# An eight-core vision block: the class row turned ahead of an output projection, the experts in three groups, the class row's down sum split between GpSimd and ScalarE

## The chip, the cores and the metric

The kernel runs on all eight cores of one Trainium2 chip. Each core computes four of the 32 images and holds its own copy of the weights; no core waits for another. The metric is device microseconds of the slowest core. Within a core five engines run side by side, each in its own program order, and wait for each other through semaphores: TensorE (PE; its weight loads are the row PEld), VectorE (DVE), ScalarE (ACT), GpSimd (POOL), and SyncE (SP), which issues the large loads and the stores.

## The reference, cut to what matters

One image gives 64 patches of 768 values and a class token. All arithmetic is float32, 192 features a token.

```python
h = concat([cls_tok, patches @ W_proj.T + b_proj])          # 65 tokens an image
h = h + attention(layernorm(h))                             # 12 heads of 64, causal, W_O
x2 = layernorm(h)
scores = sigmoid(x2 @ gate_weight.T)                        # 8 experts in 4 groups
# keep 2 groups by their summed scores, of these the 2 best experts;
# cw = their scores / (sum + 1e-6), 0 for the other experts
hid[e] = silu(x2 @ w1[e].T) * (x2 @ w3[e].T)                # 128 wide
y = sum over e of cw[e] * (hid[e] @ w2[e].T)
z = (silu(x2 @ sw1.T) * (x2 @ sw3.T)) @ sw2.T               # shared expert
h = h + y + z
```

## The kernel before

A core has 256 patch tokens in two tiles of 128, and four class tokens. Under the causal mask a class token attends to itself alone and starts the same in every image, so the class row is computed once: `c_h1`, normalised to `c_xn2`, is carried as one column (`CLS`, number 128) beside the 256 patch columns.

Each engine's program is one block in which the calls stand in the order in which the engine runs them; nothing reorders it. The parts that the change touches:

- **Attention's end.** `attend(1)` (line 450) makes tile 1's heads; ScalarE and VectorE copy them out (`z`, lines 663 and 790); `project(1)` (line 467) multiplies by W_O. VectorE's `keep_h1` then adds and takes mean and deviation, GpSimd the power (line 222), VectorE normalises into `xn2` (lines 752, 753).
- **Turning.** `turn_tile(t, ...)` (line 321) turns a normalised tile into columns, features 0 to 127 in one bank and the other 64, held twice, in a second. The class row is turned beside tile 0 in both banks (line 585). ScalarE copies the first bank to `x2_a` (lines 711, 713), VectorE the second to `x2_d` (line 815). `x2_act` and `x2_dve` count these copies, `x2_turned` the turns.
- **The gate.** `gate_a(g)` and `gate_d(g)` (lines 480, 485) multiply by the gate weights, the first by 128 features, the second by the remaining 64; g is tile 0, tile 1, or 2 for the class column, spread over 128 columns by GpSimd (`cxb`). ScalarE's exp of all three (line 715, `gate_exp`) loads a table for silu behind it; VectorE's `route` ranks the experts in 16 steps (from line 837) and calls `product(0)` behind step 8 and `product(1)` behind step 15. `g_w` holds the weights.
- **The experts.** Expert 0 is the shared one. `FFN` lists eight units: unit 0 is experts 0 to 2 on tile 0 and the class column, unit 1 the same on tile 1, units 2 to 7 are experts 3 to 8 on all 257 columns. `hidden_a(n)` (line 503) multiplies by 128 features, with w1 into one bank of a pair and w3 into the other; `hidden_d(n)` (line 513) adds the remaining 64 features, w1 on the upper half of TensorE's rows and w3 on the lower half. Each float32 product is two passes in the profile. `silu_of(n)` (ScalarE, line 672) and `product(n)` (VectorE, line 857) follow; `f_prod` counts the products. The four pairs of banks go round, so `hidden_a(n)` from unit 4 on waits for product n - 4.
- **Down.** `down(c, t)` (line 526) multiplies expert c's `hid` by w2 for tile t; VectorE's `add_down` (lines 868, 871) weighs it and adds it to `y_out`. For the class row GpSimd multiplies w2 by the one column of `hid` times its weight (`hidc`, `ysum`, lines 286, 287), three experts at a time, sums the nine (lines 290 to 296) and signals `ysum_done`; `class_down` (line 532) then sums over partitions on TensorE, ahead of the last expert's two products.

On SP's queue stand the pixels (three pieces with the projection's weights for tile 0, two for tile 1), then the query and key weights in two halves of the heads (line 191, and line 193 behind a wait for the second pixel piece), then the rest.

Of the kernel before, what the change touches and what calls it, by code (L numbers as in the profile page):

```python
# [8 lines left out]
ALU = mybir.AluOpType  # L9
# [3 lines left out]
P = 128  # L13
# [6 lines left out]

def vit_tower(nc, first, second, rows, rows_b, w_qk, w_v, w_o, w_ffn, w_2, out):

# [4 lines left out]
    D = out.shape[1]  # L27
# [19 lines left out]
    with ExitStack() as ctx:  # L47
# [3 lines left out]
        def sem(name):  # L51
            return ctx.enter_context(nc.semaphore(name))
# [4 lines left out]
        def bank(n):  # L57
# [91 lines left out]
        gate_done, gate_exp, gate_step = (sem(n) for n in ("gate_done", "gate_exp", "gate_step"))  # L149
        f_done, f_silu, f_prod, ysum_done, y_done, y_added, yc_done, yc_kept = (sem(n) for n in (  # L150
            "f_done", "f_silu", "f_prod", "ysum_done", "y_done", "y_added", "yc_done", "yc_kept"))

# [31 lines left out]
        @block.sync  # L184
        def _(sp):
            for n in range(3):
                sp.dma_start(pix0[:, 2 * n:2 * n + 2, :], first[n]).then_inc(d_pix0[n], 16)
            for n in range(2):
                sp.dma_start(pix1[:, 3 * n:3 * n + 3, :], second[n]).then_inc(d_pix1[n], 16)

            sp.dma_start(wqk[:, 0, :], w_qk[0]).then_inc(d_qk[0], 16)
            sp.wait_ge(d_pix0[1], 16)
            sp.dma_start(wqk[:, 1, :], w_qk[1]).then_inc(d_qk[1], 16)
# [12 lines left out]
            sp.dma_start(out[IMG:IMG + P, :], y_out[:, 0, :]).then_inc(stored, 16)  # L206
            sp.wait_ge(y_added, NT * NE)
            sp.dma_start(out[IMG + P:IMG + 2 * P, :], y_out[:, 1, :]).then_inc(stored, 16)
            sp.wait_ge(stored, 48)

        @block.gpsimd
        def _(pool):
# [63 lines left out]


            pool.wait_ge(d_w2, 16)
            for c0, prod in ((0, 1), (3, 5), (6, 8)):
                c1 = c0 + 3  # L280
                pool.wait_ge(f_prod, prod)
                if c0 == 0:
                    nc.gpsimd.tensor_copy(hidc[:, 0:1], hid[:, 0:1, CLS])
                    pool.wait_ge(gate_step, NGS)
                r0 = max(c0, 1)
                step(nc.gpsimd.tensor_tensor(hidc[:, r0:c1], hid[:, r0:c1, CLS], g_w[:, 2, r0 - 1:c1 - 1], ALU.mult))
                step(nc.gpsimd.tensor_tensor(ysum[:, c0:c1], w2[:, c0:c1],
                                             hidc[:, c0:c1].unsqueeze(2).to_broadcast([P, 3, D]), ALU.mult))
                if c0 == 3:
                    step(nc.gpsimd.tensor_tensor(ysum[:, 0:3], ysum[:, 0:3], ysum[:, 3:6], ALU.add))  # L290
                    step(nc.gpsimd.tensor_tensor(ysum[:, 0], ysum[:, 0], ysum[:, 1], ALU.add))
                    step(nc.gpsimd.tensor_tensor(ysum[:, 0], ysum[:, 0], ysum[:, 2], ALU.add))
                elif c0 == 6:
                    step(nc.gpsimd.tensor_tensor(ysum[:, 6], ysum[:, 6], ysum[:, 7], ALU.add))
                    step(nc.gpsimd.tensor_tensor(ysum[:, 6], ysum[:, 6], ysum[:, 8], ALU.add))
                    nc.gpsimd.tensor_tensor(ysum[:, 0], ysum[:, 0], ysum[:, 6], ALU.add).then_inc(ysum_done, 1)

        @block.tensor
        def _(pe):
# [183 lines left out]
            def gate_d(g):  # L483
                d = x2_d[0:DR, tile_columns(g)] if g < 2 else cxb[0:DR, 1, :]
                mm = pe.matmul(bank(2)[:, g * NR:(g + 1) * NR], d, gate_w[0:DR, 1, :], start=False, stop=True,
                               skip_group_check=True)
                if g == 1:
                    mm.then_inc(gate_done, 1)
# [91 lines left out]
            attend(1)  # L580
            project(1)
            turn_tile(0, xn2, xn2_done, 0, x2_turned)
            pe.wait_ge(c_step, 11)
            for part in range(2):
                pe.transpose(bank(part)[:, P:P + IMG], c_xn2[:, part * P:(part + 1) * P], ident[0:IMG, 0:IMG]
                             ).then_inc(x2_turned, 1)
            pe.wait_ge(x2_act, 1)
            hidden_a(0)
            gate_a(0)
            gate_a(2)  # L590
            turn_tile(1, xn2, xn2_done, 4, x2_turned)
            pe.wait_ge(x2_dve, 1)
# [4 lines left out]
            gate_a(1)  # L597
            hidden_a(1)
            pe.wait_ge(x2_dve, 2)
            gate_d(1)  # L600
            hidden_d(1)
            for n in (2, 3, 4):
                hidden_a(n)
            for n in (2, 3, 4):
                hidden_d(n)
            for n in (5, 6, 7):
                hidden_a(n)
            for n in (5, 6, 7):
                hidden_d(n)
# [7 lines left out]
        def _(act):  # L617
# [387 lines left out]
```

## Time and profile before

| | |
|---|---|
| median of 3 runs | 65.92 us (65.86 to 66.25) |
| the profiled execution | 65.45 us |
| its span, slowest core (core 1) | 63.7 us |
| the other cores' spans | 62.5 to 63.4 us |
| PE busy | 58.9 us (93%) |
| DVE busy | 34.6 us (54%) |
| POOL busy | 23.2 us (36%) |
| ACT busy | 21.3 us (34%) |

The span runs from the core's first to its last instruction; the time adds what lies around it. A busy share is an average over the whole span and does not say which wait ends last in a stage. All times of the rows below are microseconds from the start of core 1's span.

### The profile page before, as it was taken

What the parts mean: (1) busy time and instruction counts of PE and PEld (TensorE: products, weight loads), DVE (VectorE), ACT (ScalarE), POOL (GpSimd) and SP (SyncE); (2) the same over time, 40 slices, a digit from 0 to 9 for tenths busy, and PEclk for the clock granted to TensorE, in tenths of its full rate; (3) what the DMA queues carried; (4) which work ended last, traced back from release to release, by engine and by line L of the source; (5) the groups of instructions that cost most, each with busy time, mean ns of one, the idle gap of its engine ahead of it and who ended that gap; (6) DMA issues with size and microseconds to landing.
All of it is one profiled execution on the core that took longest, in us unless ns stands there. A gap on an engine that the chain in (4) does not pass through costs nothing.

```text
span 63.7 us, 1488 instructions; the slowest of 8 cores (62.5 to 63.7 us)
## 1 busy us (share of the span) xinstructions
PE 58.9 (93%) x573; PEld 46.5 (73%) x573; DVE 34.6 (54%) x111; ACT 21.3 (34%) x61; POOL 23.2 (36%) x54
## 2 busy tenths in 40 slices
PE   5999999799999999999999798999999999999920
PEld 1359667699879897564698796899867787899900
DVE  0044104854165568589765937310598900999950
ACT  0700002226595495839390401010860702400000
POOL 5437003060001999940003031500001599988200
PEclk9999999999999999999999999999999999999999
DMA  0597999999999852000000000000000000000003
GB/s 0 168 258 196 267 295 285 301 342 321 336 364 305 320 213 80 4 0 5 10 0 0 5 0 0 0 10 0 0 0 0 0 0 0 0 5 0 0 20 106
DMA packets 2187, 6.71 MB, mean 105 GB/s; under 512 B 250, under 2 KB 772, under 8 KB 2180
## 3 DMA queue, kind: packets, MB, share of 16 engines
q1 hardware_dynamic: 2168, 6.61, 33.4%
q8 instruction: 4, 0.07, 0.4%
q14 instruction: 3, 0.02, 0.1%
q10 hardware_dynamic: 12, 0.00, 0.0%
HBM read 6.42 MB, written 0.20 MB: 104 GB/s over the span
## 4 chain that ended last, share of the span: by engine, by line
PE 61%; DMA 13%; DVE 10%; issue 6%; SPq 3%; ACT 2%; DVEq 1%
DMA pix<-second 13%; PE pair L503 11%; PE pair L467 7%; PE pair L355 5%; PE pair L338 5%; PE pair L513 5%; PE pair L366 4%; PE pair L346 4%; DVE y_out L871 4%; PE pair L321 4%; DVE hid L857 3%; PE pair L373 3%; PE pair L450 2%; PE pair L421 2%; PE pair L308 2%
## 5 line engine op out<-in xcount | busy, mean ns | idle before, releaser
L503 PE MATMUL pair<-x_a,wffn 128*128 128x257 f32 (+2 forms) x48 | 9.2, 338 | 0.4 <-ACT x_a L711 0.3
L503 PEld LDWEIGHTS pair<-x_a,wffn 128*128 128x128 f32 x48 | 7.1, 190 | 1.8 <-DVE hid L857 0.8
L526 PE MATMUL pair<-w,hid 128*128 128x192 f32 x36 | 6.3, 329 | 0.0
L222 POOL TENSOR_TENSOR mv<-mv,power 128x1 f32<-128x1 f32 x4 | 2.2, 550 | 10.8 <-DVE mv L747 10.8
L526 PEld LDWEIGHTS pair<-w,hid 128*128 128x128 f32 x36 | 5.8, 190 | 0.3 <-issue 0.3
L302 PE MATMUL pair<-const-bfloat16-1.0 128*128 128x512 bf16 x13 | 5.0, 551 | 0.8 <-PEq L994 0.8
L308 PEld LDWEIGHTS pair<-pix 128*128 128x128 f32 x24 | 4.5, 213 | 1.6 <-DMA pix<-first 1.1
L308 PE MATMUL pair<-pix 128*128 128x192 f32 x24 | 5.3, 363 | 0.1
L513 PE MATMUL pair<-x_d,wffn 64*128 64x257 f32 (+2 forms) x48 | 5.4, 344 | 0.0
L871 DVE SCALAR_TENSOR_TENSOR y_out<-pair,g_w,y_out 128x192 f32<-128x192 f32 x16 | 5.4, 408 | 0.0
L857 DVE TENSOR_TENSOR hid<-pair,silu 128x257 f32<-128x257 f32 (+2 forms) x8 | 3.5, 454 | 3.1 <-ACT silu L672 3.0
L636 ACT ACTIVATE q<-pair,wqk 128x128 f32<-128x128 f32 x12 | 3.5, 365 | 4.6 <-PE pair L357 4.6
L672 ACT ACTIVATE silu<-pair 128x257 f32<-128x257 f32 (+2 forms) x8 | 3.2, 406 | 5.3 <-PE pair L513 5.1
L513 PEld LDWEIGHTS pair<-x_d,wffn 64*128 64x128 f32 x48 | 4.0, 186 | 0.9 <-issue 0.7
L467 PE MATMUL pair<-wo,z 128*128 128x192 f32 x24 | 4.3, 329 | 0.4 <-ACT z L663 0.4
L467 PEld LDWEIGHTS pair<-wo,z 128*128 128x128 f32 x24 | 3.8, 190 | 0.5 <-ACT z L663 0.5
L338 PE MATMUL pair<-x_a,wqk 128*128 128x128 f32 x24 | 3.6, 286 | 0.3 <-ACT x_a L620 0.3
L222 POOL TENSOR_TENSOR c_mv<-c_mv,power 4x1 f32<-4x1 f32 x2 | 1.1, 540 | 7.8 <-DVE c_mv L731 7.8
L355 PE MATMUL pair<-x_d,wqk 64*128 64x128 f32 x24 | 3.7, 289 | 0.0
L357 PE MATMUL pair<-xs_d,wqk 64*128 64x128 f32 x24 | 3.7, 289 | 0.0
L302 PEld LDWEIGHTS pair<-const-bfloat16-1.0 128*128 128x128 bf16 x13 | 1.5, 126 | 3.0 <-issue 2.7
L770 DVE TENSOR_REDUCE smax<-pair 128x6 f32<-128x390 f32 x4 | 2.2, 561 | 2.5 <-PE pair L421 2.5
(140 smaller groups left out, 109.9 us busy)
## 6 DMA issues: line engine op xcount, KB each, us to landing
wffn<-w_ffn SPq DMA_DIRECT2D x3, 576.0 KB, 11.7
wqk<-w_qk SPq DMA_DIRECT2D x2, 588.0 KB, 8.5
pix<-first SPq DMA_DIRECT2D x3, 320.0 KB, 5.3
w<-w SPq DMA_DIRECT2D x1, 864.0 KB, 14.0
wv<-w_v SPq DMA_DIRECT2D x1, 576.0 KB, 8.6
wo<-w_o SPq DMA_DIRECT2D x1, 576.0 KB, 9.6
pix<-second SPq DMA_DIRECT2D x2, 192.0 KB, 7.5
out<-y_out SPq DMA_DIRECT2D x2, 96.0 KB
```

Source lines behind the costliest of these rows:

```text
L302: pe.matmul(dst[:, 0:columns], warm, nc.const_aps.tensor(1.0, [P, columns], BF16), start=True, stop=True)
L308: mm = pe.matmul(bank(t)[:, 0:D], x, pix0[:, c, 0:D], start=(t == 0 and c == 0), stop=(c == KC - 1))
L338: pe.matmul(bank(b)[:, j * P:(j + 1) * P], wqk[:, half, j * P:(j + 1) * P], x_a[:, t, :], start=(j == 0), stop=False, skip_group_check=True)
L355: pe.matmul(bank(b)[:, j * P:(j + 1) * P], wqk[0:DR, half, c], x_d[:, t, :], start=False, stop=True, skip_group_check=True)
L357: mm = pe.matmul(bank(b + 1)[:, j * P:(j + 1) * P], wqk[DR:P, half, c], xs_d[DR:P, t, :], start=False, stop=True, skip_group_check=True)
L467: mm = pe.matmul(bank(2 + t)[:, 0:D], z[:, j, t, :], wo[:, j, :], start=(j == 0), stop=(j == HP - 1))
L503: pe.matmul(bank(b + m)[:, i * width:(i + 1) * width], wffn[:, g, w:w + P], x2_a[:, x0:x0 + width], start=(i == 0), stop=False, skip_group ...
L513: mm = pe.matmul(bank(b + m)[:, i * width:(i + 1) * width], wffn[rows, g, w:w + P], x2_d[rows, x0:x0 + width], start=False, stop=True, ski ...
L526: mm = pe.matmul(down_bank(c, t)[:, 0:D], hid[:, c, tile_columns(t)], w2[:, c, :], start=True, stop=True)
L636: ins = nc.scalar.activation(q[:, jj, t * P:(t + 1) * P], bank(4 + 2 * (n % 2))[:, j * P:(j + 1) * P], ACT.Identity, bias=bq[:, jj:jj + 1])
L857: nc.vector.tensor_tensor(hid[:, c0:c0 + count, x0:x0 + width], bank(b + 1)[:, 0:count * width].rearrange("p (e c) -> p e c", c=width), si ...
L871: ins = nc.vector.scalar_tensor_tensor(out=y_out[:, t, :], in0=src, scalar=g_w[:, t, c - 1:c], in1=y_out[:, t, :], op0=ALU.mult, op1=ALU.add)
```

## The change

The expert units run in three groups (0; 1 to 3; 4 to 7) where there were four (0; 1; 2 to 4; 5 to 7): in each group all `hidden_a` come first and then all `hidden_d`. `gate_d(1)` stands behind `gate_a(1)` and multiplies 128 rows (the second half of `x2_d` meets zero weights) instead of 64. `turn_tile(1)` moves ahead of `gate_a(2)`. The class row is turned ahead of `project(1)`.

TensorE in the program of before, from tile 1's gate on (`pair` and its number are two PSUM banks, `x2_a` rows are `hidden_a`, `x2_d` rows `hidden_d`):

```order
L480 MATMUL pair1<-wqk,x2_a 128x8
L503 MATMUL pair0<-x2_a,wffn 128x128 x6
L485 MATMUL pair1<-wqk,x2_d 128x8
L513 MATMUL pair0<-x2_d,wffn 128x128 x6
L503 MATMUL pair2<-x2_a,wffn 128x257 x2
L503 MATMUL pair1<-x2_a,wffn 128x257 x2
L503 MATMUL pair3<-x2_a,wffn 128x257 x2
L513 MATMUL pair2<-x2_d,wffn 128x257 x2
L513 MATMUL pair1<-x2_d,wffn 128x257 x2
L513 MATMUL pair3<-x2_d,wffn 128x257 x2
L503 MATMUL pair0<-x2_a,wffn 128x257 x2
L503 MATMUL pair2<-x2_a,wffn 128x257 x2
```

And in the changed program, from the same place:

```order
L498 MATMUL pair1<-wqk,x2_a 128x8
L505 MATMUL pair1<-wqk,x2_d 128x8
L523 MATMUL pair0<-x2_a,wffn 128x128 x6
L523 MATMUL pair2<-x2_a,wffn 128x257 x2
L523 MATMUL pair1<-x2_a,wffn 128x257 x2
L533 MATMUL pair0<-x2_d,wffn 128x128 x6
L533 MATMUL pair2<-x2_d,wffn 128x257 x2
L533 MATMUL pair1<-x2_d,wffn 128x257 x2
L523 MATMUL pair3<-x2_a,wffn 128x257 x2
L523 MATMUL pair0<-x2_a,wffn 128x257 x2
L523 MATMUL pair2<-x2_a,wffn 128x257 x2
L523 MATMUL pair1<-x2_a,wffn 128x257 x2
```

The gate's second product now precedes unit 1, unit 1 shares its group with units 2 and 3, and the last group holds four units, on all four pairs.

TensorE around the output projection of tile 1, before (`pt,v` is `attend(1)`, `wo,z` is `project(1)`, `c_xn2` the class row):

```order
L450 MATMUL pair2<-pt,v 64x64 x12
L467 MATMUL pair1<-wo,z 128x192 x6
L321 MATMUL pair0<-ident,xn2 128x128 x2
L585 MATMUL pair0<-ident,c_xn2 128x4 x2
L503 MATMUL pair3<-x2_a,wffn 128x129 x6
L480 MATMUL pair1<-wqk,x2_a 128x8
L480 MATMUL pair1<-wqk,cxb 128x8
L321 MATMUL pair2<-ident,xn2 128x128 x2
```

And changed:

```order
L468 MATMUL pair2<-pt,v 64x64 x12
L604 MATMUL pair0<-ident,c_xn2 128x4 x2
L485 MATMUL pair1<-wo,z 128x192 x6
L337 MATMUL pair0<-ident,xn2 128x128 x2
L523 MATMUL pair3<-x2_a,wffn 128x129 x6
L498 MATMUL pair1<-wqk,x2_a 128x8
L337 MATMUL pair2<-ident,xn2 128x128 x2
L498 MATMUL pair1<-wqk,cxb 128x8
```

The class row's two turns moved from behind tile 0's to ahead of the projection, and tile 1's turns ahead of the class column's gate.

GpSimd's class row sum before, with what each instruction waits for:

```order
L286 TENSOR_TENSOR hidc<-hid,g_w 128x2 [waits gate_step]
L287 TENSOR_TENSOR ysum<-w,hidc 128x576 [waits pool_step]
L286 TENSOR_TENSOR hidc<-hid,g_w 128x3 [waits f_prod,pool_step]
L287 TENSOR_TENSOR ysum<-w,hidc 128x576 [waits pool_step]
L290 TENSOR_TENSOR ysum<-ysum 128x576 [waits pool_step]
L291 TENSOR_TENSOR ysum<-ysum 128x192 [waits pool_step]
L292 TENSOR_TENSOR ysum<-ysum 128x192 [waits pool_step]
L286 TENSOR_TENSOR hidc<-hid,g_w 128x3 [waits f_prod,pool_step]
L287 TENSOR_TENSOR ysum<-w,hidc 128x576 [waits pool_step]
L294 TENSOR_TENSOR ysum<-ysum 128x192 [waits pool_step]
L295 TENSOR_TENSOR ysum<-ysum 128x192 [waits pool_step]
L296 TENSOR_TENSOR ysum<-ysum 128x192 [waits pool_step]
```

And changed (`yc_rows` counts ScalarE's four multiplications, which stand behind its last silu):

```order
L283 TENSOR_TENSOR hidc<-hid,g_w 128x2 [waits f_prod,gate_step]
L286 TENSOR_TENSOR ysum<-w,hidc 128x576 [waits pool_step]
L283 TENSOR_TENSOR hidc<-hid,g_w 128x2 [waits f_prod,pool_step]
L286 TENSOR_TENSOR ysum<-w,hidc 128x384 [waits pool_step]
L290 TENSOR_TENSOR ysum<-ysum 128x384 [waits pool_step]
L290 TENSOR_TENSOR ysum<-ysum 128x192 [waits pool_step] x2
L283 TENSOR_TENSOR hidc<-hid,g_w 128x2 [waits f_prod,pool_step]
L290 TENSOR_TENSOR ysum<-ysum 128x192 [waits yc_rows]
L283 TENSOR_TENSOR hidc<-hid,g_w 128x2 [waits f_prod,pool_step]
L290 TENSOR_TENSOR ysum<-ysum 128x192
L290 TENSOR_TENSOR ysum<-ysum 128x192 [waits yc_rows,pool_step] x2
```

GpSimd multiplies five experts' rows instead of nine and adds the other four one at a time as ScalarE hands them over.

The diff of that, and of the load of the first half of the query and key weights, which becomes two transfers with a semaphore each:

```diff
-            sp.dma_start(wqk[:, 0, :], w_qk[0]).then_inc(d_qk[0], 16)
+            sp.dma_start(wqk[:, 0, 0:2 * HF], w_qk0_a).then_inc(d_qk[0], 16)
+            sp.dma_start(wqk[:, 0, 2 * HF:], w_qk0_d).then_inc(d_qk0_d, 16)
             sp.wait_ge(d_pix0[1], 16)
...
+            def class_hidden(c0, c1, prod):
+                pool.wait_ge(f_prod, prod)
+                return nc.gpsimd.tensor_tensor(hidc[:, c0:c1], hid[:, c0:c1, CLS], g_w[:, 2, c0 - 1:c1 - 1], ALU.mult)
...
+            step(class_hidden(1, 3, 1))
+            class_rows(0, 3)
+            step(class_hidden(3, 5, 4))
+            class_rows(3, 5)
+            step(add_rows(0, 3, 2))
+            step(add_rows(0, 1))
+            step(add_rows(0, 2))
+            class_hidden(5, 7, 6).then_inc(hidc_set, 1)
+            pool.wait_ge(yc_rows, 2)
+            step(add_rows(0, 5))
+            class_hidden(7, NE, 8).then_inc(hidc_set, 1)
+            step(add_rows(0, 6))
+            pool.wait_ge(yc_rows, 3)
+            step(add_rows(0, 7))
+            pool.wait_ge(yc_rows, 4)
+            add_rows(0, 8).then_inc(ysum_done, 1)
...
             def queries_and_keys_d(n):
...
+                if n == 0:
+                    pe.wait_ge(d_qk0_d, 16)
...
+            pe.wait_ge(pt_kept, 4)
             pe.wait_ge(c_step, 11)
...
             for n in range(8):
                 silu_of(n)
+            act.wait_ge(d_w2, 16)
+            for c in range(5, NE):
+                act.wait_ge(hidc_set, 1 if c < 7 else 2)
+                nc.scalar.activation(ysum[:, c], w2[:, c], ACT.Copy, scale=hidc[:, c:c + 1]).then_inc(yc_rows, 1)
```

## Rows read from the trace of the kernel before

**Rows 1.** Head of the page.

```profile
span 63.7 us, 1488 instructions; the slowest of 8 cores (62.5 to 63.7 us)
```

**Rows 2.** Chain of work that ended last, 35 to 64: start, length, what.

```profile
38.33 0.22 PE pair L321 x2
38.55 0.16 PE pair L585
38.74 0.28 ACT x_a L711
...
54.95 0.43 DVE hid L857
```

**Rows 3.** TensorE's weight loads in order of time: start, length, ..., [idle before <-releaser].

```profile
47.55 0.73 PEld L503 LDWEIGHTS pair<-x_a,wffn 128*128 128x128 f32 x4 [0.47 <-DVE hid L857]
```

**Rows 4.** TensorE's products in order of time, 42 to 60.

```profile
42.65 0.39 PE L480 MATMUL pair<-wqk,x_a 128*128 128x8 f32 x2
42.89 1.58 PE L503 MATMUL pair<-x_a,wffn 128*128 128x128 f32 x12
44.40 0.27 PE L485 MATMUL pair<-wqk,x_d 64*128 64x8 f32 x1
...
45.49 3.20 PE L503 MATMUL pair<-x_a,wffn 128*128 128x257 f32 x12
48.62 1.57 PE L513 MATMUL pair<-x_d,wffn 64*128 64x257 f32 x12
50.12 2.87 PE L503 MATMUL pair<-x_a,wffn 128*128 128x257 f32 x12
52.91 1.57 PE L513 MATMUL pair<-x_d,wffn 64*128 64x257 f32 x12
54.41 5.47 PE L526 MATMUL pair<-w,hid 128*128 128x192 f32 x32
59.72 0.49 PE L532 MATMUL pair<-ysum,ones 128*128 128x192 f32 x2
```

**Rows 5.** VectorE and TensorE in order of time, tile 1's turn.

```profile
40.45 0.34 DVE L753 TENSOR_SCALAR xn<-h,mv 128x128 f32<-128x128 f32 x1
...
41.34 0.39 PE L485 MATMUL pair<-wqk,x_d 64*128 64x8 f32 x2
```

**Rows 6.** ScalarE and VectorE in order of time, from the gate on.

```profile
45.03 1.28 ACT L717 ACT_TABLE_LOAD   x1
45.12 0.18 DVE L837 TENSOR_SCALAR g_sc<-g_t 128x24 f32<-128x24 f32 x1 [3.38 <-ACT g_t L715]
...
49.32 0.53 DVE L857 TENSOR_TENSOR hid<-pair,silu 128x384 f32<-128x384 f32 x1
...
53.66 1.25 ACT L672 ACTIVATE silu<-pair 128x257 f32<-128x257 f32 x3 [3.05 <-PE pair L513]
```

**Rows 7.** GpSimd in order of time, the class row's sum.

```profile
50.02 0.19 POOL L286 TENSOR_TENSOR hidc<-hid,g_w 128x2 f32<-128x2 f32 x1 [2.00 <-DVE g_w L851]
50.29 1.15 POOL L287 TENSOR_TENSOR ysum<-w,hidc 128x576 f32<-128x576 f32 x1
...
53.01 1.40 POOL L290 TENSOR_TENSOR ysum<-ysum 128x576 f32<-128x576 f32 x1
...
58.70 0.59 POOL L296 TENSOR_TENSOR ysum<-ysum 128x192 f32<-128x192 f32 x1
```

**Rows 8.** VectorE and TensorE's weight loads in order of time, ahead of tile 1's projection.

```profile
34.83 0.30 DVE L737 TENSOR_SCALAR c_xn<-c_h,c_mv 4x64 f32<-4x64 f32 x1
...
36.11 1.92 PEld L467 LDWEIGHTS pair<-wo,z 128*128 128x128 f32 x12 [0.46 <-ACT z L663]
```

**Rows 9.** Second half of the query and key weights: issue, landing time, first use.

```profile
6.50 0.33 SPq L193 DMA_DIRECT2D wqk<-w_qk  x1
...
DMA to landing us min/median/max: 7.9/7.9/7.9
...
14.97 0.75 PEld L338 LDWEIGHTS pair<-x_a,wqk 128*128 128x128 f32 x6
```

More of the change, by code:

```diff
@@ L18, with vit_tower @@
 SUM_EPS = 1e-06
-def vit_tower(nc, first, second, rows, rows_b, w_qk, w_v, w_o, w_ffn, w_2, out):
+def vit_tower(nc, first, second, rows, rows_b, w_qk0_a, w_qk0_d, w_qk1, w_v, w_o, w_ffn, w_2, out):
     D = out.shape[1]
@@ L130, in vit_tower @@
         d_qk = [sem(f"d_qk{n}") for n in range(2)]
+        d_qk0_d = sem("d_qk0_d")
         d_ffn = [sem(f"d_ffn{n}") for n in range(3)]
@@ L149, in vit_tower @@
         gate_done, gate_exp, gate_step = (sem(n) for n in ("gate_done", "gate_exp", "gate_step"))
-        f_done, f_silu, f_prod, ysum_done, y_done, y_added, yc_done, yc_kept = (sem(n) for n in (
-            "f_done", "f_silu", "f_prod", "ysum_done", "y_done", "y_added", "yc_done", "yc_kept"))
+        f_done, f_silu, f_prod, hidc_set, yc_rows, ysum_done, y_done, y_added, yc_done, yc_kept = (sem(n) for n in (
+            "f_done", "f_silu", "f_prod", "hidc_set", "yc_rows", "ysum_done", "y_done", "y_added", "yc_done", "yc_kept"))
         UNITS = [(0, 0), (0, 1), (1, 0), (1, 1)]
@@ L189, in _ @@
                 sp.dma_start(pix1[:, 3 * n:3 * n + 3, :], second[n]).then_inc(d_pix1[n], 16)
-            sp.dma_start(wqk[:, 0, :], w_qk[0]).then_inc(d_qk[0], 16)
+            sp.dma_start(wqk[:, 0, 0:2 * HF], w_qk0_a).then_inc(d_qk[0], 16)
+            sp.dma_start(wqk[:, 0, 2 * HF:], w_qk0_d).then_inc(d_qk0_d, 16)
             sp.wait_ge(d_pix0[1], 16)
-            sp.dma_start(wqk[:, 1, :], w_qk[1]).then_inc(d_qk[1], 16)
+            sp.dma_start(wqk[:, 1, :], w_qk1).then_inc(d_qk[1], 16)
             sp.wait_ge(d_pix0[2], 16)
@@ L242, in _ @@
             inverse_deviation(mv1[:, 1, 1:2], ln1[1], 3)
-            pool.wait_ge(d_qk[0], 16)
+            pool.wait_ge(d_qk0_d, 16)
             nc.gpsimd.tensor_copy(k[:, :, :, NQ], bk.unsqueeze(2).to_broadcast([P, HP, IMG])).then_inc(kcls_set, 1)
@@ L275, in _ @@
             nc.gpsimd.tensor_copy(cxb[:, 1, :], x2_d[:, CLS:CLS + 1].to_broadcast([P, P])).then_inc(cxb_done, 1)
-            pool.wait_ge(d_w2, 16)
[L279 to L296, printed above, removed]
@@ new lines, in class_hidden, with class_rows, add_rows @@
+            def class_hidden(c0, c1, prod):
+                pool.wait_ge(f_prod, prod)
+                return nc.gpsimd.tensor_tensor(hidc[:, c0:c1], hid[:, c0:c1, CLS], g_w[:, 2, c0 - 1:c1 - 1], ALU.mult)
+            def class_rows(c0, c1):
+                step(nc.gpsimd.tensor_tensor(ysum[:, c0:c1], w2[:, c0:c1],
+                                             hidc[:, c0:c1].unsqueeze(2).to_broadcast([P, c1 - c0, D]), ALU.mult))
+            def add_rows(to, c, count=1):
+                return nc.gpsimd.tensor_tensor(ysum[:, to:to + count], ysum[:, to:to + count], ysum[:, c:c + count],
+                                               ALU.add)
@@ new lines, in _ @@
+            pool.wait_ge(d_w2, 16)
+            pool.wait_ge(f_prod, 1)
+            nc.gpsimd.tensor_copy(hidc[:, 0:1], hid[:, 0:1, CLS])
+            pool.wait_ge(gate_step, NGS)
+            step(class_hidden(1, 3, 1))
[7 more added lines that the diff above has]
+            pool.wait_ge(yc_rows, 2)
@@ L483, in gate_d @@
             def gate_d(g):
-                d = x2_d[0:DR, tile_columns(g)] if g < 2 else cxb[0:DR, 1, :]
-                mm = pe.matmul(bank(2)[:, g * NR:(g + 1) * NR], d, gate_w[0:DR, 1, :], start=False, stop=True,
+                rows = P if g == 1 else DR
+                d = x2_d[0:rows, tile_columns(g)] if g < 2 else cxb[0:rows, 1, :]
+                mm = pe.matmul(bank(2)[:, g * NR:(g + 1) * NR], d, gate_w[0:rows, 1, :], start=False, stop=True,
                                skip_group_check=True)
@@ L580, in _ @@
             attend(1)
-            project(1)
-            turn_tile(0, xn2, xn2_done, 0, x2_turned)
+            pe.wait_ge(pt_kept, 4)
             pe.wait_ge(c_step, 11)
@@ L586, in _ @@
                              ).then_inc(x2_turned, 1)
+            project(1)
+            turn_tile(0, xn2, xn2_done, 0, x2_turned)
             pe.wait_ge(x2_act, 1)
@@ L589, in _ @@
             gate_a(0)
+            turn_tile(1, xn2, xn2_done, 4, x2_turned)
             gate_a(2)
-            turn_tile(1, xn2, xn2_done, 4, x2_turned)
             pe.wait_ge(x2_dve, 1)
@@ L597, in _ @@
             gate_a(1)
-            hidden_a(1)
             pe.wait_ge(x2_dve, 2)
             gate_d(1)
-            hidden_d(1)
-            for n in (2, 3, 4):
+            for n in (1, 2, 3):
                 hidden_a(n)
-            for n in (2, 3, 4):
+            for n in (1, 2, 3):
                 hidden_d(n)
-            for n in (5, 6, 7):
+            for n in (4, 5, 6, 7):
                 hidden_a(n)
-            for n in (5, 6, 7):
+            for n in (4, 5, 6, 7):
                 hidden_d(n)
@@ L979 @@
                            np.broadcast_to(np.asarray(L0_ffn_gate_bias), (128, 8))], 1)
+    qk0 = np.concatenate([both(w_q[:, :half], w_k[:, :half]), b_heads], 1)
     arrays = {
@@ L984 @@
         "rows_b": np.stack([np.asarray(L0_tok_b_proj), np.asarray(L0_attn_b_O)]),
-        "w_qk": np.stack([np.concatenate([both(w_q[:, :half], w_k[:, :half]), b_heads], 1),
-                          np.concatenate([both(w_q[:, half:], w_k[:, half:]), gate], 1)]),
+        "w_qk0_a": qk0[:, :2 * half],
+        "w_qk0_d": qk0[:, 2 * half:],
+        "w_qk1": np.concatenate([both(w_q[:, half:], w_k[:, half:]), gate], 1),
         "w_v": both(w_v[:, :half], w_v[:, half:]),
```

## The prediction

> **What bounds the kernel now.** I read four views, in this order. The first was the head of the page: the slowest core spans 63.7 us, and the eight lie between 62.5 and 63.7 [rows 1]. The reader is to see that a time here is the time of one core. The second was the chain of work that ended last. From 36 us to the experts' last run it is TensorE's, with two places where another engine ends last. One is the turning of tile 0, where ScalarE's copy of 129 columns waits for both turns of tile 0 and one of the class row, though it reads only the first half of each [rows 2]. The other is a wait of 0.47 us in the middle of the experts [rows 3]. The third was TensorE in order of time [rows 4], where each stretch of the experts is a run of one kind: `hidden_a` on all 128 rows of the array (line 503) or `hidden_d` on its two halves (line 513). The fourth was the other engines around these waits, since whoever frees a bank or finishes the class row sets what TensorE may do next [rows 5 to 9].
>
> What a pass costs, and what a change of kind costs, follows from two rows. Twelve `hidden_a` passes of 257 columns reach from 50.12 to 52.91, 2.79 us. The four passes that were held up reach from 47.55 to 48.62, 1.07 us. Each stretch holds one change of kind, so eight passes cost 1.72 us, one costs 0.215 us, and the change of kind (the late start of the first pass and of the first pass behind the run) costs 2.79 - 12 x 0.215 = 0.21 us. The `hidden_d` runs agree: 48.62 to 50.12 is 1.50 us for six pairs of passes, 6 x 0.215 + 0.21 [rows 3, 4].
>
> From the last run's end at 54.41 the order is fixed: VectorE's last product ends at 54.95 + 0.43 = 55.38, then 18 down products go against 18 adds, with the class row's sum between (line 532) [rows 2, 4]. TensorE's 32 passes from 54.41 to 59.72 are 0.166 us apart without a hole, so what comes earlier at 54.41 comes earlier at the end, as long as the class row's sum is there.
>
> **The change part by part.**
>
> *The runs.* Before, tile 0, tile 1, units 2 to 4 and units 5 to 7 make four groups, each with an `a` run and a `d` run; afterwards there are three. Two runs fall away: 2 x 0.21 = **0.42 us**, all on TensorE's path [rows 4].
>
> *The wait at 47.55.* `hidden_a(4)` waits there for the first product [rows 3]. Units 2 to 4 took from 45.49 to 48.62, 3.13 us; the same twelve passes without a wait took 2.79 [rows 4]. The difference, **0.34 us**, goes if unit 4 no longer has to wait. Whether it does is worked out from the routing, next.
>
> *The gate ahead of unit 1.* `gate_d(1)` moves from the head of `hidden_d(1)` to a place right behind `gate_a(1)`, and on 128 rows, so it changes no kind. There it costs what `gate_a(1)` costs, 42.65 to 42.89, 0.24 us. Where it stood, gate and six pairs took 44.40 to 45.49, 1.09 us; six pairs of 128 columns are 6 x 0.11 = 0.66 (the `a` run of twelve, 42.89 to 44.40, gives 0.11 each beside its change of kind), and 0.21 is the change, so the gate took 0.22. Net **0**, between -0.05 and +0.05 [rows 4]. By the Trainium skill, "TensorEngine Tiling (Array Packing)", Instruction Overhead, a product of few columns costs about 60 columns' time; at the 215 ns per 257 columns of the rows two passes would be an estimated 0.10 us and the sum 0.12 us larger; the row of 0.24 decides against it here.
>
> What this move buys is time for others. The last gate matmul stands at 42.84 instead of 44.40, so ScalarE's table load (45.03, 1.28 us) and VectorE's routing (from 45.12) start 1.6 us earlier [rows 4, 6]. TensorE then goes: unit 1 from 43.1, 1.4 us; units 2 and 3, 8 x 0.215; the `d` run from 46.3, 0.66 + 4 x 0.215 + 0.21; so unit 4 starts at 48.0 and unit 5 at 49.0. The first product, awaited until 47.55, is there by 46.0. Unit 5 needs the second, step 15 of the routing: it ended at 49.32 + 0.53 = 49.85, less 1.6 is 48.25. It also needs `silu(1)`, whose input now comes out of the `d` run at 47.2; silu 0.42, product 0.53 and two hand-overs of 0.04 give 48.25 as well. So there is cover of 0.75 us. Products 3 and 4 follow 0.45 apart, for units that start 0.86 apart.
>
> *The class row's turn.* Its two turns leave 38.55 (0.16 us) and are put ahead of `project(1)`; ScalarE's copy then waits for one turn of tile 0 instead of two and one more: 0.11 + 0.16 = 0.27 us earlier, and so does `hidden_a(0)` [rows 2]. But what follows is `turn_tile(1)`, and its second half is normalised only at 40.45 + 0.34 = 40.79, which hangs on `project(1)` through VectorE and GpSimd and not on the turns. From 40.79: hand-over 0.05, turn 0.11, `gate_a(2)` 0.24, change of kind 0.10, so `gate_d(0)` at 41.29 where it stood at 41.34 [rows 5]. Of the 0.27 only **0.05 us** is kept, between 0 and 0.10. The new place is in a pause: TensorE's weight loads sit idle for 0.46 us until 36.11, and the row that is turned is ready at 34.83 + 0.30 = 35.13 [rows 8]. Two changes of kind at 0.20 with 0.08 for the turns take 0.48: it just fits. Without that cover the change of kind lies on the path, 0 to +0.2 us; I take 0, since the pause is as long as the need, and keep 0.2 for the range.
>
> *The class row's sum.* GpSimd's part is hidden now, by little: it ends at 58.70 + 0.59 = 59.29, and line 532 runs at 59.72 [rows 4, 7]. TensorE will want it 0.81 earlier, at 58.9. Left as it was, its second third would wait for product 5, which now comes fourth from last: 55.38 - 0.81 - 3 x 0.43 = 53.3; from the end of its first third to its last add it took 51.44 to 59.29, 7.85 us [rows 2, 7], so it would end at 61.1 and cost 2.2 us. Regrouped, it starts at 50.02 - 1.6 or just behind product 2, 48.5; rows for three experts 1.15, two experts between 0.59 and 1.15, the double add between 0.59 and 1.40, two adds of 0.59, three small ones of 0.19, and 0.08 between each, at most 6.0 us in all: ready by 54.5. ScalarE's `silu(7)` ends at 53.66 + 1.25 - 0.81 = 54.10; its multiplications of 192 columns cost at most what a silu of 257 does, 0.42 each, so two are there at 54.95. Add 0.67, small product 0.27 and three more adds of 0.67 end at **57.9**, 1.0 us ahead of need [rows 6, 7]. So it costs nothing, and its cover is that 1.0 us.
>
> *The split load.* One more transfer on SP's queue, 0.33 us of issuing, ahead of a wait for the second pixel piece, which holds the next issue until 6.50 anyway [rows 9]. The first use of these weights also waits for ScalarE's x_a, so I take an earlier first half at 0, between -0.1 and +0.1.
>
> **Sum.** 0.42 + 0.34 + 0.05 + 0 = 0.81 us. The profiled execution took 65.45 us, of which 63.7 is the span; it would take 64.64. It lay 0.47 below the median of the three runs, 65.92, so the forecast for a median is 65.92 - 0.81 = **65.1**.
>
> **The rivals.**
>
> *The wait moves into the group of four.* Four units now hold all four pairs of banks, and `hidden_a(5)` to `(7)` wait for products 2 to 4. If the routing does not gain its 1.6 us, product 2 stays at 49.85, unit 5 waits 0.85 and starts anew for 0.1, and the time is 65.1 + 0.95 = 66.05, above the time before. It decides once product 2 ends after 49.0; with half the gain of the routing the wait is 0.05 and the time 65.3. Middle: 65.5. For it speaks the present wait, of just this sort [rows 3]; against it that the gate's last matmul is put 1.6 us earlier and nothing stands between.
>
> *The turn doesn't fit.* The change of kind ahead of `project(1)` is paid on the path, 0.1 to 0.2 us: 65.3.
>
> *The class row becomes last.* Were each hand-over between ScalarE and GpSimd 0.4 us longer (four lie behind one another), the sum would end at 59.5 and the time be 65.7; it decides from 58.9. Against it: 1.0 us of cover worked out with the dearest rows.
>
> *Slower: the split load delays the arrivals.* Transfers share the core's queues, and two smaller pieces may move worse than one. The second half of the weights is issued at 6.50 and lands 7.9 us later, at 14.4; its first use is at 14.97 [rows 9], so 0.57 us is hidden and the rest costs its full length. Pixels have no cover: the eight cores differ by 1.2 us in span under one program [rows 1], so arrivals may move that much, and the time would be 65.1 + 1.2 = 66.3. It is slower than before from a delay of 0.81 us. By the Trainium skill, "DMA: Bandwidth & Descriptors", Anatomy of one DMA, a transfer has about 2.0 us that do not depend on its size (stated for GpSimd's path); put one behind the other, that would be an estimated 2.0 - 0.57 = 1.4 us of waiting, 66.6. Against both: the pixels are issued ahead of the split piece, and the bytes are the same.
>
> **How the numbers follow.** Forecast 65.1, chance 0.62, of which 0.10 lies where sizes come out small and the gain stays under 1%. The wait moves, 65.5: 0.12. The turn doesn't fit, 65.3: 0.09. The class row last, 65.7: 0.04. Arrivals late, 66.3 in the middle: 0.08, half of it slower by over 1%. A larger gain than the sum, 64.7: 0.05. One per cent, 0.66 us, is about what a measurement of this kernel can tell from no change: the three runs before spread over 0.6%. Faster by over 1%: 0.52 + 0.05 = 0.57; within 1%: 0.10 + 0.12 + 0.09 + 0.04 + 0.04 = 0.39; slower: 0.04. The range reaches from 64.8 (the forecast with 0.3 us less, near what the runs differ by) to 65.8 (the wait moved with most of its price), and leaves out the late arrivals.
>
> **What would show it.** In the changed kernel's rows: no idle weight load ahead of the fourth expert unit; `a` passes of units 4 to 7 in one run of 16 x 0.215 + 0.21 = 3.65 us; the gate's exp 1.6 us earlier; ScalarE's x_a copy 0.27 earlier after `project(1)`, yet `gate_d(0)` only 0.05 earlier; the last GpSimd add some 0.9 us ahead of the class row's product; from the first query product to the last add a stretch 0.81 us shorter. A wait on a product in the run of units 4 to 7, an idle ahead of the class row's product, or a longer stretch up to the first query product would make the forecast wrong.

## The result and the profile after

The changed kernel takes 64.92 us (median of 20 runs, 64.45 to 65.4), the kernel before 65.81 (20 runs beside them, 65.26 to 67.2). The medians differ by 0.89 us; the ratio, 0.9875 (interval 0.985 to 0.99), makes it 0.82 us, between 0.66 and 0.99. Slow runs, over 1.5% above a kernel's fastest, are left out of the ratios, as one of 73.51 us with one load below. The time is inside the range of the forecast; of the 0.18 us between 64.92 and 65.1, 0.11 is that the kernel before came out at 65.81 here and not at 65.92.

A time contains the wait for the pixels, and that varies: the first query product starts between 10.95 and 13.11 us after the span's start, by core and run. So I compare a **stretch**: from the start of the first query product to the end of VectorE's last add, median of the eight cores. Its ends before and after, TensorE's and VectorE's rows in order of time (columns as in [rows 4]), first before:

```profile
12.42 0.91 PE L338 MATMUL pair<-x_a,wqk 128*128 128x128 f32 x6 [0.34 <-ACT x_a L620]
...
60.63 0.72 DVE L871 SCALAR_TENSOR_TENSOR y_out<-pair,g_w,y_out 128x192 f32<-128x192 f32 x2
```

The same two rows after, with TensorE between them from the class row's turn on:

```profile
12.25 0.91 PE L354 MATMUL pair<-x_a,wqk 128*128 128x128 f32 x6 [0.19 <-ACT x_a L639]
...
35.55 0.28 PE L604 MATMUL pair<-ident,c_xn 4*128 4x4 f32 x2
35.97 2.19 PE L485 MATMUL pair<-wo,z 128*128 128x192 f32 x12
...
40.42 0.58 PE L337 MATMUL pair<-ident,xn 128*128 128x128 f32 x2
40.84 0.29 PE L498 MATMUL pair<-wqk,cxb 128*128 128x8 f32 x2
41.05 0.39 PE L505 MATMUL pair<-wqk,x_d 64*128 64x8 f32 x2
...
42.36 0.39 PE L498 MATMUL pair<-wqk,x_a 128*128 128x8 f32 x2
42.61 0.37 PE L505 MATMUL pair<-wqk,x_d 128*128 128x8 f32 x2
42.83 3.32 PE L523 MATMUL pair<-x_a,wffn 128*128 128x128 f32 x20
46.08 1.81 PE L533 MATMUL pair<-x_d,wffn 64*128 64x128 f32 x20
47.82 3.73 PE L523 MATMUL pair<-x_a,wffn 128*128 128x257 f32 x16
51.48 2.00 PE L533 MATMUL pair<-x_d,wffn 64*128 64x257 f32 x16
53.42 5.47 PE L546 MATMUL pair<-w,hid 128*128 128x192 f32 x32
58.72 0.49 PE L552 MATMUL pair<-ysum,ones 128*128 128x192 f32 x2
...
59.63 0.72 DVE L894 SCALAR_TENSOR_TENSOR y_out<-pair,g_w,y_out 128x192 f32<-128x192 f32 x2
```

On these cores the stretch goes from 48.93 (60.63 + 0.72 - 12.42) to 48.10. The medians are 48.94 before and 48.12 after, **0.82 us less**: as far as the interval of the ratio tells, the whole change of the time lies in the stretch. As a median over the cores the stretch repeats within about 0.05 (48.12 and 48.11 in two profiles of the changed kernel), so it tells 0.1 us where the time of a run doesn't; single cores can lie up to 0.6 above it, as one load shows below.

Answering [rows 3], the wait of 0.47 is gone: the whole group of four is one row, 47.82 to 51.48, which is 3.66 us (3.65 was forecast). Its weight loads:

```profile
47.82 3.33 PEld L523 LDWEIGHTS pair<-x_a,wffn 128*128 128x128 f32 x16 [0.33 <-issue]
```

The 0.33 has no releaser: TensorE waited for nothing that the profile shows. The routing and product 2 (the second, `product(1)`), which unit 5 needs, stand in VectorE's rows in order of time, answering [rows 6]:

```profile
43.31 0.18 DVE L860 TENSOR_SCALAR g_sc<-g_t 128x24 f32<-128x24 f32 x1 [1.97 <-ACT g_t L734]
...
47.59 0.56 DVE L880 TENSOR_TENSOR hid<-pair,silu 128x384 f32<-128x384 f32 x1
```

From the first query product the routing starts at 31.06, before at 45.12 - 12.42 = 32.70: 1.64 earlier. Product 2 ends at 48.15, and unit 5 starts at 47.82 + 4 x 0.215 + 0.1 = 48.78: cover 0.63 us (forecast 0.75).

The class row's sum on GpSimd, answering [rows 7], in order of time:

```profile
48.59 1.15 POOL L286 TENSOR_TENSOR ysum<-w,hidc 128x576 f32<-128x576 f32 x1
...
55.63 1.94 POOL L290 TENSOR_TENSOR ysum<-ysum 128x192 f32<-128x192 f32 x3
```

The last add ends at 57.57, 1.15 us ahead of the class row's product at 58.72. And the chain of work that ended last, from tile 1's projection to tile 1's turn (start, length, what):

```profile
38.19 0.37 DVE h L831
...
39.43 0.56 POOL mv L224
40.02 0.36 DVE xn L775
40.42 0.58 PE pair L337 x2
```

ScalarE's copy of tile 0, in ScalarE's rows in order of time:

```profile
38.30 0.27 ACT L730 COPY x_a<-pair 128x129 f32<-128x129 f32 x1 [2.30 <-PE pair L337]
```

It starts 26.05 us behind the first query product, before 38.74 - 12.42 = 26.32: 0.27 earlier, as forecast. As forecast too, the chain here no longer passes through ScalarE's copy of tile 0, as in [rows 2], but through VectorE's and GpSimd's normalisation of tile 1.

### The profile page after: what moved, and what is told of

Read it like the earlier page. It is cut to its first block, busy times and chain, and to the rows that moved or that the text cites. A ratio compares the mean times of both kernels' runs of the same rounds, so it can differ in the third digit from the quotient of the medians.

```text
span 62.6 us, 1501 instructions; the slowest of 8 cores (61.5 to 62.6 us)
## 1 busy us (share of the span) xinstructions
PE 58.4 (93%) x573; PEld 46.9 (75%) x573; DVE 34.8 (56%) x111; ACT 23.0 (37%) x65; POOL 22.1 (35%) x55
## 4 chain that ended last, share of the span: by engine, by line
PE 78%; DVE 10%; issue 5%; ACT 1%; POOL 1%; DVEq 1%
PE pair L523 11%; PE pair L318 8%; PE pair L324 7%; PE pair L485 7%; PE pair L373 5%; PE pair L354 5%; PE pair L533 5%; PE pair L384 4%; PE pair L337 4%; PE pair L362 4%; DVE y_out L894 4%; PE pair L468 3%; DVE hid L880 3%; PE pair L391 3%; PE pair L439 2%
## 5 line engine op out<-in xcount | busy, mean ns | idle before, releaser
L523 PE MATMUL pair<-x_a,wffn 128*128 128x257 f32 (+2 forms) x48 | 8.7, 334 | 0.2 <-ACT x_a L730 0.2
L290 POOL TENSOR_TENSOR ysum<-ysum 128x192 f32<-128x192 f32 (+1 forms) x7 | 4.6, 651 | 1.4 <-ACT ysum L742 1.0
L533 PE MATMUL pair<-x_d,wffn 64*128 64x257 f32 (+2 forms) x48 | 4.9, 339 | 0.0
## 6 DMA issues: line engine op xcount, KB each, us to landing
w<-w SPq DMA_DIRECT2D x1, 864.0 KB, 13.5
```

Source lines behind the costliest of these rows:

```text
L290: return nc.gpsimd.tensor_tensor(ysum[:, to:to + count], ysum[:, to:to + count], ysum[:, c:c + count], ALU.add)
L523: pe.matmul(bank(b + m)[:, i * width:(i + 1) * width], wffn[:, g, w:w + P], x2_a[:, x0:x0 + width], start=(i == 0), stop=False, skip_group ...
L533: mm = pe.matmul(bank(b + m)[:, i * width:(i + 1) * width], wffn[rows, g, w:w + P], x2_d[rows, x0:x0 + width], start=False, stop=True, ski ...
```

## The experiments

The theory is the sum of the prediction: 0.42 for the two runs, 0.34 for the wait of unit 4, 0.05 for the turns, nothing for the rest. The rivals are those of the prediction, and that another part of the change carries the gain. Stretches are medians of eight cores; the times of one load and two groups are medians of 6 runs, those of the other experiments one run each, good for a few tenths of a us. The kernel before took between 65.64 and 65.94 beside them, so the times are no finer than that.

| kernel | made from | stretch | against its parent | time |
|---|---|---|---|---|
| before | | 48.94 | | 65.81 |
| changed | before | 48.12 | -0.82 | 64.92 |
| four groups | changed | 48.52 | +0.40 | 65.3 |
| gate on halves | changed | 48.30 | +0.18 | 65.42 |
| sum on GpSimd | changed | 50.61 | +2.49 | 67.26 |
| gate first | before | 48.64 | -0.30 | 65.05 |
| turns alone | before | 48.85 | -0.09 | 65.38 |
| turn behind | changed | 48.11 | -0.01 | 64.58 |
| routing 1.6 late | changed | 49.10 | +0.98 | 65.98 |
| routing 0.5 late | changed | 48.12 | 0 | 65.14 |
| one load | changed | 48.13 | +0.01 | 65.16 |
| two groups | changed | 47.83 | -0.29 | 64.60 |

**Four groups.** The last group is split in two.

```diff
-            for n in (4, 5, 6, 7):
-                hidden_a(n)
-            for n in (4, 5, 6, 7):
-                hidden_d(n)
+            for g in ((4, 5), (6, 7)):
+                for n in g:
+                    hidden_a(n)
+                for n in g:
+                    hidden_d(n)
```

> The changed kernel with its last group of four units split in two groups of two (4 and 5, then 6 and 7), nothing else. Measured is the stretch from the first query product to the end of the last add: 48.93 us before, 48.10 changed. Theory, a group costs two changes of kind on TensorE's path: 48.10 + 0.42 = 48.52, and the last group's runs start anew with 0.21 us each. Rival, the gain came from the wait that went and the number of groups is worth nothing: 48.10, within 0.05.

TensorE's rows in order of time, from unit 4 to the down products:

```profile
48.24 2.00 PE L523 MATMUL pair<-x_a,wffn 128*128 128x257 f32 x8
50.17 1.14 PE L533 MATMUL pair<-x_d,wffn 64*128 64x257 f32 x8
51.24 2.00 PE L523 MATMUL pair<-x_a,wffn 128*128 128x257 f32 x8
53.17 1.14 PE L533 MATMUL pair<-x_d,wffn 64*128 64x257 f32 x8
54.23 5.47 PE L546 MATMUL pair<-w,hid 128*128 128x192 f32 x32
```

Unit 4 to the down products takes 54.23 - 48.24 = 5.99 where the changed kernel took 53.42 - 47.82 = 5.60. No wait stands in it. So a group costs 0.40 us, as its two changes of kind did in the sum (0.42).

**Gate on halves.** `gate_d(1)` keeps its place and multiplies 64 rows again, which puts two changes of kind around it.

```diff
-                rows = P if g == 1 else DR
+                rows = DR
```

> The changed kernel with the gate's second product for tile 1 at its new place but on 64 rows, as the other second products are, so that TensorE changes kind ahead of it and behind it. Theory, the price hangs on the change of kind and not on long runs: two changes, 0.42 us, so the stretch is 48.10 + 0.42 = 48.52. Rival, a change costs only where a wide run has to be finished: at most 0.2, so 48.3 or less.

```profile
43.15 0.39 PE L498 MATMUL pair<-wqk,x_a 128*128 128x8 f32 x2
43.47 0.39 PE L505 MATMUL pair<-wqk,x_d 64*128 64x8 f32 x2
43.78 3.34 PE L523 MATMUL pair<-x_a,wffn 128*128 128x128 f32 x20
```

From `gate_a(1)` to unit 1 it takes 0.63 us, in the changed kernel 42.36 to 42.83, 0.47. Here my theory fell and its rival held: two changes of kind beside passes of 8 columns cost 0.16 to 0.18 together, not 0.42. The 128 rows are worth having, by less than half of what a group of wide passes is.

**Sum on GpSimd.** The sum of the kernel before replaces the regrouped one, and ScalarE's four multiplications go.

```diff
...
-            act.wait_ge(d_w2, 16)
-            for c in range(5, NE):
-                act.wait_ge(hidc_set, 1 if c < 7 else 2)
-                nc.scalar.activation(ysum[:, c], w2[:, c], ACT.Copy, scale=hidc[:, c:c + 1]).then_inc(yc_rows, 1)
```

> The changed kernel with the class row's sum as before: GpSimd alone, three experts at a time, the second three behind the product of unit 4. Theory, the sum's regrouping costs nothing and is needed: the sum ends 7.85 us after that product, some 2.2 us behind the place where TensorE wants it, and the stretch is 48.10 + 2.2 = 50.3, longer than before. Rival, the sum has room left and its regrouping is worth nothing: 48.10.

TensorE's row of the class row's product:

```profile
61.51 0.59 PE L539 MATMUL pair<-ysum,ones 128*128 128x192 f32 x2 [2.14 <-POOL ysum L299]
```

TensorE idles 2.14 us ahead of it (forecast: 2.2). From the start of the down products (53.91) to this product it takes 7.60, in the changed kernel 58.72 - 53.42 = 5.30: 2.30 more. (The 2.14 is less because it counts from the modelled end of the down products, 53.91 + 5.47 = 59.38; in the changed kernel this end is 53.42 + 5.47 = 58.89, and the product starts 0.17 ahead of it.) The stretches of the eight cores differ here (the quickest is 2.35 longer than the changed kernel's). Of the 0.33 that this core has beyond the 2.30, 0.26 lies ahead of 20 us, from a wait for the second half of the query and key weights on (see one load). So the regrouping is a condition of the gain: without it the change is slower than before, by 1.67 in the stretch (50.61 - 48.94) and 1.45 in the times.

**Gate first.** The kernel before, with `gate_d(1)` on 128 rows right behind `gate_a(1)` and nothing else of the change.

```diff
+                rows = P if g == 1 else DR
...
-            hidden_a(1)
...
+            hidden_a(1)
```

The removed `hidden_a(1)` stood ahead of the wait for `x2_dve` and `gate_d(1)`, the added one stands behind them.

> The kernel before with one edit: the gate's second product for tile 1 right behind the first, on 128 rows, ahead of unit 1's run. Groups, turns, load and class sum as before. Theory, this alone ends the wait for the first product: 48.93 - 0.34 = 48.59, and no idle weight load ahead of unit 4. Rival, the wait is not the routing's but the first silu's behind its own unit, and stays: 48.93.

```profile
45.41 2.87 PE L504 MATMUL pair<-x_a,wffn 128*128 128x257 f32 x12
48.20 1.57 PE L514 MATMUL pair<-x_d,wffn 64*128 64x257 f32 x12
```

Units 2 to 4 now take 2.79 us where [rows 4] had 3.13: the wait of unit 4 is gone, and the stretch is 0.30 shorter. From `gate_a(1)` to this group it takes 45.41 - 42.56 = 2.85, before 45.49 - 42.65 = 2.84, so the gate's new place is free.

**Turns alone.** The kernel before, with both changes to the turns: the class row's ahead of `project(1)`, tile 1's ahead of `gate_a(2)`. **Turn behind** undoes the first of them in the changed kernel; its edit:

```diff
-            pe.wait_ge(pt_kept, 4)
+            project(1)
+            turn_tile(0, xn2, xn2_done, 0, x2_turned)
             pe.wait_ge(c_step, 11)
...
-            project(1)
-            turn_tile(0, xn2, xn2_done, 0, x2_turned)
```

> The kernel before with the turns alone moved: the class row's ahead of tile 1's projection, tile 1's ahead of the class column's gate. Four groups, gate, load and class sum as before. Theory by the prediction: 0.05 us, so the stretch is 48.93 - 0.05 = 48.88. By the changed kernel's trace, where the gate's second product for tile 0 stood 0.115 earlier: 48.93 - 0.115 = 48.82. Rival, ScalarE's copy that comes 0.27 earlier is kept in full: 48.66.

> The changed kernel with the class row's turn back behind tile 0's, and tile 1's turns still ahead of the class column's gate. Theory, the class row's turn gives a time that the next turn waits away, and what counts is the order of tile 1's turn and the gate: the stretch is 48.10 to 48.15. Rival, the turn is worth its 0.27: 48.37.

TensorE with the turns alone (its first query product starts at 12.42):

```profile
40.59 0.58 PE L321 MATMUL pair<-ident,xn 128*128 128x128 f32 x2
41.01 0.29 PE L480 MATMUL pair<-wqk,cxb 128*128 128x8 f32 x2
41.23 0.39 PE L485 MATMUL pair<-wqk,x_d 64*128 64x8 f32 x2
```

And with the class row's turn behind (first query product at 12.38):

```profile
39.02 1.61 PE L523 MATMUL pair<-x_a,wffn 128*128 128x129 f32 x12 [0.29 <-ACT x_a L729]
...
40.60 0.54 PE L337 MATMUL pair<-ident,xn 128*128 128x128 f32 x2
40.97 0.29 PE L498 MATMUL pair<-wqk,cxb 128*128 128x8 f32 x2
41.19 0.39 PE L505 MATMUL pair<-wqk,x_d 64*128 64x8 f32 x2
```

`gate_d(0)` stands 28.81 behind the first query product in both, 28.80 in the changed kernel and 28.92 before. So both kernels have the whole gain of the turns, 0.1 us. Tile 1's turns ahead of the class column's gate bring it by themselves; beside them, that the class row turns earlier gives nothing, although it makes the copy and `hidden_a(0)` earlier (26.64 behind the first query product with the turn behind, 38.62 - 12.25 = 26.37 in the changed kernel), since all of it is lost again at tile 1's second half. What the class row's earlier turn gives without the other move, no run shows. An estimate from before's rows speaks for more: moved 0.27 forward, the class column's gate (40.74) starts at 40.47, and tile 1's second turn at about 40.83, just when its half is there (40.79 and a hand-over); then `gate_d(0)` gains nearly the whole 0.27, and putting the turns ahead of the gate takes part of that away.

**Routing 1.6 late, routing 0.5 late.** An add over 1470 or 430 columns of the experts' weights, which is no part of the computation, holds up VectorE ahead of the routing.

```diff
...
+            some = wffn[:].rearrange("p g c -> p (g c)")[:, 0:1470]
+            nc.vector.tensor_tensor(idle[:], some, some, ALU.add)
```

> The changed kernel with an addition of 1470 columns, not part of the computation, ahead of VectorE's routing, some 1.6 us. Theory, the second product has about 0.6 us of cover (it ends at 48.15 in the changed kernel's trace, unit 5 starts at about 48.8), and what goes beyond is paid on TensorE with a restart of 0.1: the stretch is 48.10 + 1.6 - 0.6 + 0.1 = 49.2, with an idle weight load ahead of unit 5. Rival, the last group has no need of the products so early, or the routing is off the path: 48.10.

> The same addition with 430 columns, some 0.5 us. Theory: inside the cover of 0.6 us, so 48.10. Rival, any lateness of the routing is paid: 48.6.

TensorE with the longer add:

```profile
48.34 1.14 PE L524 MATMUL pair<-x_a,wffn 128*128 128x257 f32 x4
50.19 2.87 PE L524 MATMUL pair<-x_a,wffn 128*128 128x257 f32 x12 [0.71 <-DVE hid L881]
```

This is the rival "the wait moves into the group of four", made to happen: unit 5 waits for product 2. Product 2 ended 1.47 later than in the changed kernel, counted from the first query product; less the cover of 0.63 that leaves 0.84, and with 0.1 for the new start 0.94. Measured: 0.98. With the short add product 2 comes 0.4 later, and nothing is paid. So the cover is there, and the earlier gate carries it: without the 1.6 us it gave, the group of four would have given back more than its own 0.40.

**One load.** The first half of the query and key weights is one transfer again.

```diff
-            sp.dma_start(wqk[:, 0, 0:2 * HF], w_qk0_a).then_inc(d_qk[0], 16)
-            sp.dma_start(wqk[:, 0, 2 * HF:], w_qk0_d).then_inc(d_qk0_d, 16)
+            sp.dma_start(wqk[:, 0, :], w_qk[0]).then_inc(d_qk[0], 16)
...
```

> The changed kernel with the first half of the query and key weights in one transfer, as before. Theory, the split load is worth nothing: the stretch stays at 48.10, and the time at 64.9 to 65.0, ratio to before 0.987. Rival, the split load brought part of the gain by earlier first products: ratio 0.990 or more. Second rival, the split load delays arrivals: ratio 0.985 or less.

It gave 65.16 (6 runs), ratio to before 0.9875 (0.9829 to 0.992). Since its effect, if any, is ahead of the stretch, it was run again beside the changed kernel itself:

> The changed kernel as it is, beside the next one on the same chip, since traces of eight-core runs show what the prediction had not: with the load in one transfer the first query product waits for it on 12 of 32 cores, with the split load on none of 64. Theory, the split takes that wait away from some cores, but the slowest core is slow by its pixels, so the time gains little: the two kernels within 0.2 us of each other, ratio to before about 0.987. Rival, the split is worth what the waits are long, 0.3 us or more.

> The changed kernel with the load in one transfer, as in the earlier run of this kernel. Theory: within 0.2 us of the changed kernel, the first query product waiting for weights on about a third of the cores. Rival: 0.3 us or more above it.

The changed kernel gave 64.72, ratio 0.9882 (0.9845 to 0.9919), the one load 64.70 (five runs), ratio 0.9867 (0.9835 to 0.9899). The difference can't be told from nothing, down to the 0.2 us that six runs tell. Yet the waits that the split is about exist. In the first of the runs with one load, TensorE's first query products on core 4:

```profile
13.11 0.71 PE L352 MATMUL pair<-x_a,wqk 128*128 128x128 f32 x4 [0.98 <-DMA wqk<-w_qk]
```

The first query product otherwise starts 0.14 us behind ScalarE's x_a copy. With one transfer it started later than that, by 0.02 to 0.92 us, on 12 of the 40 cores of five profiles (the count in the expectation above should read 11 of 32); with two, on none of the 72 cores of nine. But it didn't start earlier for that: at 12.02 us on the mean of the 40 cores, at 11.99 on that of the 72, and on the latest core of a profile at 12.57 and 12.60 on the mean. The x_a copies, which the pixels' branch ends in, were done at 11.78 and 11.85 on the mean; the single profiles' means lie between 11.54 and 11.98, so whether the pixels come later with two transfers is not shown.

The next transfer on SP's queue is the second half of the query and key weights. On the mean of the cores it was issued at 5.59 us and landed at 13.8 with one transfer ahead of it, and at 5.81 and 14.0 with two; the means of single profiles overlap (landing at 13.5 to 14.0 and at 13.7 to 14.3). Its first use normally stands 2.65 behind the first query product. With two transfers it came 0.13 to 0.52 later on 9 of the 72 cores, waiting for this transfer, and with one on none of the 40 (at most 0.05 later). TensorE's weight load for it, on the slowest core of two groups:

```profile
15.67 0.74 PEld L354 LDWEIGHTS pair<-x_a,wqk 128*128 128x128 f32 x6 [0.57 <-DMA wqk<-w_qk]
```

So one wait went and another came; that the split brings the second rests on these counts. The 9 cores are in five of the nine profiles, and in four of these the slowest core is among them; there the wait lengthens the profiled time, and the median stretch doesn't see it. The two profiles of the changed kernel itself have none.

**Two groups.** The same idea carried further: unit 0's `hidden_d` joins the group of units 1 to 3, all gate products use 128 rows, and the products, which would then hold up the routing, follow it.

```diff
-                rows = P if g == 1 else DR
+                rows = P
...
-            hidden_d(0)
...
-            for n in (1, 2, 3):
+            for n in (0, 1, 2, 3):
                 hidden_d(n)
...
-            route({8: lambda: product(0), 15: lambda: product(1)})
-            for n in range(2, 8):
+            route({})
+            for n in range(8):
```

> The changed kernel with two groups instead of three: units 0 to 3 in one, 4 to 7 in the other, all second gate products on 128 rows ahead of unit 1, and the routing's sixteen steps ahead of all products. Theory, each group less is worth two changes of kind where no product comes late: the stretch is 48.10 - 0.42 = 47.68 and the time 64.9 - 0.4 = 64.5, ratio to before 0.981. Rival, unit 0's half-array products were filler while tile 1 was being turned, so TensorE waits for what it gave up, or the products come late for units 4 and 5: 48.1 or more.

```profile
41.72 0.29 PE L498 MATMUL pair<-wqk,cxb 128*128 128x8 f32 x2
41.86 0.37 PE L505 MATMUL pair<-wqk,x_d 128*128 128x8 f32 x2
...
42.75 3.32 PE L523 MATMUL pair<-x_a,wffn 128*128 128x128 f32 x20
46.00 2.48 PE L533 MATMUL pair<-x_d,wffn 64*128 64x129 f32 x32
48.41 3.73 PE L523 MATMUL pair<-x_a,wffn 128*128 128x257 f32 x16
```

It took 64.60 us (6 runs), ratio to before 0.9788 (0.9742 to 0.9833), and the stretch is 0.29 shorter than the changed kernel's: faster than both, though by less than the 0.42 expected. Where the rest went: in the changed kernel the two gates and unit 0's `d` run take 41.05 to 42.36, 1.31 us. Here the gates take 41.86 to 42.30, 0.44, and the `d` run is longer by 2.41 - 1.74 = 0.67, together 1.11: 0.20 gained. The other 0.09 lies beside 8-column passes: from the class column's gate to `gate_d(0)` it takes 41.86 - 41.72 = 0.14, in the changed kernel 0.21, and from `gate_a(1)` to `gate_d(1)` 0.23 for 0.25. It fits the finding of the gate on halves: a change of kind that touches a pass of 8 columns is cheap, so there is less to save.

## Why the prediction was near, and which step failed

- **The runs**, 0.42: right. One group costs 0.40 (four groups).
- **The wait of unit 4**, 0.34: right in its cause. It falls to the gate's place alone, 0.30 in the stretch and 0.34 in the group's rows (gate first).
- **The gate at no cost**: right, 2.85 against 2.84 us up to the next group. Not foreseen is how the 128 rows matter: 0.18 and not 0.42.
- **The turns**, 0.05: this is the step that failed. Measured were 0.12 at `gate_d(0)` and 0.09 in the stretch of the turns alone, at the upper bound of 0.10 or just over it. The size was off because I charged the class column's gate ahead of `gate_d(0)` with 0.24 and a change of kind of 0.10, and the rows show both in 41.05 - 40.84 = 0.21; that is 0.13 less, of which a longer turn and hand-over took back 0.06. And it stood under the wrong name: it was credited to the class row's turn, which beside the other move is worth 0 (turn behind). Its other half held: the turn fits into the pause. `project(1)` starts 23.72 behind the first query product before (36.14 - 12.42) and after (35.97 - 12.25).
- **The class row's sum**: right as to its price of nothing and 2.2 us otherwise. It ends 45.32 behind the first query product, at 57.74 on before's scale (57.9 forecast).
- **The split load**, 0: right within what the times tell, for another reason than the one given. With one transfer the first use does wait for the weights on 12 of 40 cores; with two that wait is gone, and the second half is waited for on 9 of 72. The prediction took the cover of 0.57 us from one core, and it isn't there on every core (one load).
- **Product 2**: cover 0.63 for 0.75, mostly because it ends 1.52 earlier and not 1.6 (37.43 behind the first query product before, 35.91 after, medians).

The single edits give 0.40 + 0.30 + 0.09 = 0.79 of the 0.82, and the remaining 0.03 is less than the stretch can tell. So the sum of 0.81 met 0.82 although its terms were a little large in two places (0.76 forecast, 0.70 measured for runs and wait) and too small in one; that these cancel to 0.01 is luck. Of the rivals, the moved wait and the class row's sum were shown to be real prices (0.98 and 2.49) that this change doesn't pay. Late arrivals were not seen at the first query product (12.57 and 12.60 us on the latest core), but the second half of the weights did come late on 9 of 72 cores, by up to 0.52; the rival had the place right, and the median of the times shows no price for it.

## What to carry to other kernels

Passes of one kind are worth bringing together where they are wide: price the change of kind from rows with the same width of pass, since beside narrow ones it was less than half. Regrouping on the bounding engine only paid because two other engines were moved along with it; check for each group the last product that its banks wait for, and what the sum at the end needs. When a transfer is split, look also at the next one on its queue, on every core. To tell 0.1 us in a program whose start depends on arrivals, compare a stretch that begins behind them, as a median over the cores.

## What the runs showed of the hardware

- A change between passes on 128 rows and passes on the array's two halves cost about 0.20 us between passes of 257 columns (0.40 for a group's two) and about 0.09 beside passes of 8 columns (0.18 for two).
- Splitting one transfer of weights into two took away the first query product's waits for them (12 of 40 cores against 0 of 72), and the product started no earlier (12.02 and 11.99 us). The next transfer on the queue was waited for on 9 of the 72 cores, 0.13 to 0.52 us, and on none of the 40.
